# Moving the low halves of the weight split to GpSimd, and the third block of each stack to ScalarE's DMA queue

**Trace summary.** How to read it: one execution, slowest core, us unless ns; L and a number is a source line. 1 busy time by engine, 2 the same in 40 slices (tenths; PEclk the granted TensorE clock), 3 DMA queues, 4 the chain that set the end, 5 groups by cost and what they waited for, 6 DMA issues and landing times. The chain is left out here.

```text
span 872.4 us, 14507 instructions
## 1 busy us (share of the span) xinstructions
PE 757.7 (87%) x4969; PEld 667.7 (77%) x4969; DVE 528.7 (61%) x1260; ACT 354.8 (41%) x680; POOL 156.3 (18%) x172
## 2 busy tenths in 40 slices
PE   5969898895997889789799889888789799999998
PEld 1748777794886778679678678687779789999865
DVE  2848666754764775574586576563745344555676
ACT  3633553352353445244444334434344344444411
POOL 0213012012211201211211121101200001070330
PEclk9869998897999899989999999889899899999989
DMA  7973235425624543552562453357536687641143
GB/s 285 347 251 79 98 88 172 163 59 148 205 97 129 170 161 91 165 155 73 150 189 98 132 172 107 100 134 310 194 109 242 221 287 233 225 132 61 56 126 121
DMA packets 77293, 138.16 MB, mean 158 GB/s; under 512 B 11665, under 2 KB 47914, under 8 KB 74290
## 3 DMA queue, kind: packets, MB, share of 16 engines
q1 hardware_dynamic: 65426, 103.57, 38.3%
q0 software_dynamic: 6096, 28.32, 9.5%
q10 hardware_dynamic: 5712, 5.51, 1.8%
HBM read 62.37 MB, written 49.82 MB: 129 GB/s over the span
## 5 line engine op out<-in xcount | busy, mean ns | idle before, releaser
L1013 PE MATMUL ps_pv<-v_rows,att 128*128 128x96 f32 x1024 | 142.5, 286 | 27.4 <-ACT att L577 25.9
L1013 PEld LDWEIGHTS ps_pv<-v_rows,att 128*128 128x128 f32 x1024 | 133.6, 203 | 32.7 <-ACT att L577 24.9
L785 DVE TENSOR_REDUCE rowmax<-ps_s 128x2 f32<-128x512 f32 x128 | 87.8, 689 | 51.2 <-PE ps_s L965 50.3
L577 ACT ACTIVATE att<-ps_a 128x512 f32<-128x512 f32 x128 | 75.0, 592 | 90.8 <-PE ps_a L993 90.8
L993 PE MATMUL ps_a<-stacks 100*128 100x256 f32 x256 | 61.8, 325 | 32.8 <-issue 26.7
L908 PE MATMUL ps_mm<-early,xt_or_ght 128*128 128x512 f32 x172 | 78.9, 458 | 11.0 <-DVE xt_or_ght L714 6.7
L490 POOL TENSOR_TENSOR sq<-qkraw 128x512 f32<-128x512 f32 x28 | 29.9, 1069 | 304.2 <-ACT qkraw L550 304.2
L993 PEld LDWEIGHTS ps_a<-stacks 100*128 100x128 f32 x256 | 45.7, 204 | 48.1 <-issue 30.1
L1419 DVE CAST hid_hi<-hid_f 128x256 fp32r<-128x256 f32 x118 | 35.6, 301 | 74.7 <-ACT hid_f L1347 73.6
L583 ACT ACTIVATE half_split<-half_src 128x512 fp32r<-128x512 f32 x44 | 27.7, 630 | 108.1 <-DMA split_scratch<-half_split 103.9
L909 PE MATMUL ps_mm<-early,xt_or_ght 128*128 128x512 f32 x172 | 70.2, 408 | 0.0
(11 more groups left out here) (358 smaller groups left out, 1843.7 us busy)
## 6 DMA issues: line engine op xcount, KB each, us to landing
stacks<-group_T SPq DMA_DIRECT2D x384, 64.0 KB, 2.0
split_scratch<-half_split SPq DMA_DIRECT2D x44, 512.0 KB, 3.0
half_src<-in_e_w SPq DMA_DIRECT2D x40, 256.0 KB, 3.6
ring_late<-split_scratch POOLq DMA_DIRECT2D x9, 1024.0 KB, 5.6
early<-split_scratch POOLq DMA_DIRECT2D x7, 1024.0 KB, 5.1
y_scratch<-gh_tok SPq DMA_DIRECT2D x1, 6400.0 KB
early<-split_scratch SPq DMA_DIRECT2D x6, 1024.0 KB, 12.8
gh_tok<-slots_scratch SPq DMA_DIRECT2D x21, 256.0 KB, 2.6
```

The source lines that it names most:

```text
L577: act.activation(att[:, h % 4, :], b_a[h % 2][:], ACT.Exp).then_inc(a_exp, 1)
L785: dve.tensor_reduce(rowmax[:, (h // HG) % 2, :, h % HG], b_s[h % 2][:].rearrange("p (t k) -> p t k", t=TB), AX.X, ALU.max).then_inc(v_max, 1)
L1013: mm = pe.matmul(b_pv[:, o:o + PVW], att[:, h % 4, k * SEQ + t * P:k * SEQ + (t + 1) * P], v_rows[:, k, h * VW:h * VW + PVW], start=k == 0 ...
```

**Old kernel.**

| what | value |
|---|---|
| time, median of 3 runs | 875.7 us (875.43 to 876.02) |
| the profiled execution, its time / its span | 874.08 us / 872.4 us |
| TensorE (PE) busy | 757.7 us, 87% |
| VectorE (DVE) busy | 528.7 us, 61% |
| ScalarE (ACT) busy | 354.8 us, 41% |
| GpSimd (POOL) busy | 156.3 us, 18% |
| `half_lo` on VectorE, L780 | 44 times, 691 ns each |
| `half_hi` on ScalarE, L583 | 44 times, 630 ns each; 103.9 us idle before them, behind the store of `half_split` |
| square on GpSimd (L490), of as many elements as `half_lo` | 28 times, 1069 ns each |
| q/k/v matmul of 512 columns on TensorE, L909 | 172 times, mean 408 ns |
| DMAs that build stacks | 384, 64 KB each, 2.0 us from issue to landing |
| attention | from about 62 us to 620 us, some 74 us for a batch |

**Reference program.**

```python
xn = rms_norm(x, g_norm) * (1.0 + scale) + shift       # scale, shift = split(emb @ W_emb + b_emb)
q, k, v = (xn @ W_qkv) split into 16 heads of 32
q, k = rms_norm(q, g_q), rms_norm(k, g_k)
attn = softmax(einsum('bhqd,bhkd->bhqk', q, k) * d ** -0.5)
o = einsum('bhqk,bhkd->bhqd', attn, v)                 # back to (b, n, dim)
y = o + o @ W_out
h = y @ down_w + down_b                                # then the router, top 2 of 8 experts
out = x + experts(gelu(h)) @ up_w + gelu(y) @ core_w + biases
```

**Modification.** The subtraction `half_lo` goes from VectorE to GpSimd, whose program is now stepped like those of the others; the halves' steps are moved one or two later (1, 4, 7, ... become 3, 6, 9, ...). The four parts of `group_T` are laid out as q low, q high, k high, k low, so that the third block of a stack (q high, k high) lies in one piece; SyncE issues two DMAs for a stack and ScalarE the third, in its own program: four after the last copy of a batch, four at step 2, then one a step.

```diff
             def by_feature(g, part):
-                return group_T[:, g % 2, :].rearrange("p (a l n) -> p a l n", a=2, l=2)[:, :, part, :]
+                pieces = group_T[:, g % 2, :].rearrange("p (i n) -> p i n", i=4)
+                return pieces[:, 0:4:3, :] if part else pieces[:, 1:3, :]
...
+            def stack_free(eng, b, h):
+                eng.wait_ge(v_Tlo, NG * b + h // HG + 1)
+                if h >= 8:
+                    eng.wait_ge(e_ST, HEADS * b + h - 8 + 1)
+                elif b >= 1:
+                    eng.wait_ge(e_ST, HEADS * b)
+                    if h >= HG:
+                        eng.wait_ge(e_down, TB * b)
...
-            HALF_STEPS = [()] + [(1, 4, 7, 10, 13, 16, 19)] + [(1, 3, 6, 8, 11, 13, 16, 19)] * 2 + [(1, 4, 7, 10, 13, 16, 19)] * (NB - 5) + [()]
+            HALF_STEPS = [()] + [(3, 6, 9, 12, 15, 18, 20)] + [(3, 5, 8, 10, 13, 15, 18, 20)] * 2 + [(3, 6, 9, 12, 15, 18, 20)] * (NB - 5) + [()]
...
                 def build_stack(b, h):
+                    stack_free(sp, b, h)
                     g, j = h // HG, h % HG
...
-                    pieces = group_T[j * DH:(j + 1) * DH, g % 2, :].rearrange("p (a n) -> p a n", a=4).bitcast(F32)
-                    for r, src in enumerate((pieces[:, 0:4:2, :], pieces[:, 1:3, :], pieces[:, 0:4:3, :])):
+                    pieces = group_T[j * DH:(j + 1) * DH, g % 2, :].rearrange("p (i n) -> p i n", i=4).bitcast(F32)
+                    for r in range(2):
                         sp.dma_start(stacks[r * DH:(r + 1) * DH, h % 8, :].rearrange("p (a n) -> p a n", a=2).bitcast(F32),
-                                     src).then_inc(d_stack[h % 8], 16)
+                                     pieces[:, r:r + 3:2, :]).then_inc(d_stack[h % 8], 16)
...
+                def half_lo(u):
+                    pool.wait_ge(a_half, u + 1)
+                    pool.tensor_tensor(half_split[:, 1, :], half_src[:, u % 2, :], half_split[:, 0, :].bitcast(F32),
+                                       ALU.subtract).then_inc(p_half, 1)
...
                 for b in range(NB):
+                    for s in range(HEADS + LAG):
+                        if s < HEADS and s % HG == HG - 1:
+                            if b + 1 < NB:
+                                chunk(b + 1, s // HG)
+                            between(b, s // HG)
+                        if (b, s) in half_at:
+                            half_lo(half_at[b, s])
+                    if b >= 1:
+                        scatter(pool, b - 1)
...
+                def build_high(b, h):
+                    stack_free(act, b, h)
+                    j = h % HG
+                    act.dma_start(stacks[2 * DH:QW, h % 8, :].bitcast(F32),
+                                  group_T[j * DH:(j + 1) * DH, h // HG % 2, SEQ:3 * SEQ].bitcast(F32)).then_inc(d_stack[h % 8], 16)
...
+                        if s == 2:
+                            for h in range(HG, 2 * HG):
+                                build_high(b, h)
+                        if 2 * HG <= s + 2 < HEADS:
+                            build_high(b, s + 2)
                         if (b, s) in half_at:
                             half_hi(half_at[b, s])
...
                     act.activation(half_split[:, 0, :], b_a[0][:], ACT.Copy).then_inc(a_ghT, 1)
+                    if b + 1 < NB:
+                        for h in range(HG):
+                            build_high(b + 1, h)
...
-                        if (b, s - 1) in half_at:
-                            half_lo(half_at[b, s - 1])
```

More of the change, by code:

```diff
@@ L274, in adaln_moe_program @@
             e_core, v_core, e_ghT, a_ghT, v_ghT = sem("e_core"), sem("v_core"), sem("e_ghT"), sem("a_ghT"), sem("v_ghT")
-            d_half, a_half, v_half, d_split = [sem("d_half0"), sem("d_half1")], sem("a_half"), sem("v_half"), sem("d_split")
+            d_half, a_half, p_half, d_split = [sem("d_half0"), sem("d_half1")], sem("a_half"), sem("p_half"), sem("d_split")
             d_bias, p_bias = sem("d_bias"), sem("p_bias")
@@ L373, in load_half @@
                     if u >= 2:
-                        sp.wait_ge(v_half, u - 1)
+                        sp.wait_ge(p_half, u - 1)
                     sp.dma_start(half_src[:, u % 2, :], halves[u]).then_inc(d_half[u % 2], 16)
                 def store_half(u):
-                    sp.wait_ge(v_half, u + 1)
+                    sp.wait_ge(p_half, u + 1)
                     sp.dma_start(split_dram[:, u, :, :], half_split[:].bitcast(F32)).then_inc(d_split, 16)
                 def build_stack(b, h):
+                    stack_free(sp, b, h)
                     g, j = h // HG, h % HG
[L384 to L390, removed]
-                    pieces = group_T[j * DH:(j + 1) * DH, g % 2, :].rearrange("p (a n) -> p a n", a=4).bitcast(F32)
-                    for r, src in enumerate((pieces[:, 0:4:2, :], pieces[:, 1:3, :], pieces[:, 0:4:3, :])):
+                    pieces = group_T[j * DH:(j + 1) * DH, g % 2, :].rearrange("p (i n) -> p i n", i=4).bitcast(F32)
+                    for r in range(2):
                         sp.dma_start(stacks[r * DH:(r + 1) * DH, h % 8, :].rearrange("p (a n) -> p a n", a=2).bitcast(F32),
-                                     src).then_inc(d_stack[h % 8], 16)
+                                     pieces[:, r:r + 3:2, :]).then_inc(d_stack[h % 8], 16)
                 def store_ght(b):
@@ L482, in _ @@
                 g_b = gqk[:].unsqueeze(1).to_broadcast([P, HEADS, DH])
-                for b in range(NB):
[L484 to L501, removed]
@@ L502, in _, with chunk @@
-                for n in range(4):
-                    between(NB - 1, n)
-                scatter(pool, NB - 2)
+                def chunk(b, n):
+                    pool.wait_ge(a_mm, 6 * b + n + 1)
+                    if b >= 1:
+                        pool.wait_ge(v_ss, 4 * b + n - 1)
+                        pool.tensor_tensor(sq[:, n % 2, :], qkraw[:, b % 2, n, :], qkraw[:, b % 2, n, :], ALU.mult).then_inc(p_sq, 1)
+                    if n % 2 == 0:
+                        if b == 0:
+                            pool.wait_ge(v_ada, V_GAINS)
+                        else:
+                            pool.wait_ge(p_sq, 4 * (b - 1) + n + 1)
+                        q = qkraw[:, b % 2, n, :].rearrange("p (h d) -> p h d", d=DH)
+                        pool.tensor_tensor(q, q, g_b, ALU.mult).then_inc(p_gq, 1)
@@ new lines, in half_lo @@
+                def half_lo(u):
+                    pool.wait_ge(a_half, u + 1)
+                    pool.tensor_tensor(half_split[:, 1, :], half_src[:, u % 2, :], half_split[:, 0, :].bitcast(F32),
+                                       ALU.subtract).then_inc(p_half, 1)
+                for n in range(4):
+                    chunk(0, n)
+                for b in range(NB):
+                    for s in range(HEADS + LAG):
[5 more added lines that the diff above has]
+                            half_lo(half_at[b, s])
+                    if b >= 1:
+                        scatter(pool, b - 1)
@@ L607, in _ @@
                 load_table(ACT.Exp)
+                for h in range(HG):
+                    build_high(0, h)
                 for b in range(NB):
@@ L776, in norm @@
                                           ALU.mult).then_inc(v_norm, 1)
[L778 to L781, removed]
                 def row_max(b, h):
```

**After the run.** The kernel now needs 1.1% less time.

The changed kernel takes 866.42 us (median of 4, 859.88 to 869.07) against 875.86 us for the kernel before: a ratio of 0.9891, 95% interval 0.9845 to 0.9936. It is faster by about 9 us, or 1.1%, which is clear of noise; the forecast was a gain of 33 us.

A forecast was written before the change was run, and what follows sets the result against it. The prediction took TensorE to bound the attention, standing still early in six batches. From 875.7 us it took 34 for waits, added 6 for ScalarE's issues, took 5 for faster matmuls: 843 us, between 825 and 866.

The forecast's parts named there:

- The chain early in the batch: Early in six weight-splitting batches, SyncE's twelve issues (7.82 us), store, half_hi and half_lo leave TensorE idle 8.84 us before transposed scores.
- That ScalarE stays in the chain: half_hi still waits for the store, so a wait for the exponentials of some 3 us a batch, 18 in all, remains.
- the sum of what remains: Of 52.6 us of TensorE waits in the attention, 18 us were to remain, so 34 us gained.
- the 52.6: TensorE's attention waits the change can reach: 26.7 us in the chain before transposed scores plus 25.9 us for the exponentials.
- The gain of 5 us by the clock: Without the idle time some ten matmuls a batch, 0.63 us each, save 0.2 us or less: 5 us in all.
- GpSimd's `half_lo` at 1.07 us: GpSimd's subtraction at step 3 was to take about 1.07 us, by its same-size square, instead of 0.69.
- ScalarE's issues, 0.8 us a batch, 6 us lost: Four issues before the next batch's copies and four at step 2 delay TensorE about 0.8 us a batch, 6 in eight.
- The way to slower that the forecast named: ScalarE's issues block exponentials and copies for 83 us and the store wait only moves to ScalarE: about 885 us; slower 0.08.

**Why the gain was about a quarter of the forecast.**

Taken apart, with ScalarE issuing the third block of every stack in all four (time as a ratio to the kernel before, 95% interval in brackets):

| low halves on | old steps (1, 4, ..., 16, 19) | new steps (3, 6, ..., 18, 20) |
|---|---|---|
| VectorE | 0.977 (0.970 to 0.984) | 1.024 (1.018 to 1.031) |
| GpSimd | 0.966 (0.960 to 0.973) | 0.989 (0.985 to 0.994), the change |

**The main cause.** The change has three parts. ScalarE's issues (with the new layout and the new order of GpSimd's program) bring 2.3%. GpSimd at the old steps may bring about 1% more; the two intervals overlap, so that is not clear of noise. But the move of the steps gives back 2.3% of the time (0.966 to 0.989). `half_split` is a single buffer, so ScalarE waits in its program for the store of the half before. The new steps put the last two halves at 18 and 20, two steps apart instead of three (16 and 19), with ScalarE's last exponential behind the second. In all six batches TensorE waited there for 2.2 to 2.9 us, 15.9 us in sum, and behind such a wait some of its matmuls ran at 1.2 GHz (a granted clock of 0.50). With that one half alone moved behind the last exponential the kernel took 843.4 us, 0.9695 of the kernel before; with a second buffer for the halves, so that ScalarE waits only for the store before the last one, 831.2 us, 0.9552.

Point by point:

- *The chain early in the batch* (SyncE's twelve issues, the store, ScalarE's `half_hi`, VectorE's `half_lo`, the row maxima, TensorE) was read rightly. TensorE's idle time in front of the transposed scores fell from 8.84 us to 1.47 us in the batch that the forecast had read.
- *That ScalarE stays in the chain, with some 3 us a batch left, 18 in all,* was right for the early part of the batches: the changed kernel has there one main wait, of 1.48 to 3.84 us, in each of the six batches, 16.2 us in sum, for an exponential or for a copy of q and k.
- *The step that failed is the sum of what remains:* 18 us left of the 52.6, so 34 gained. TensorE's waits in front of the transposed scores, for the exponentials and for the copies of q and k were 53.7 us before and 50.7 after. The sum took the early wait for the only one. The new steps were in the diff, and the loop could have been worked out from the trace before: `half_hi` 0.63 us, `half_lo` about 1 us, a store of 3.0 us from issue to landing. In one batch of the changed kernel this loop took 5.0 us at the end of the batch (`half_hi` of step 18 at 312.49, of step 20 at 317.50), and ScalarE had been free for the second since 314.09, only 1.6 us after the first, as TensorE goes through the last steps fast. The waits of 15.9 us at the end of the batches were missing from the sum. It also counted all 26.7 us in front of the transposed scores as waits of the chain. Only two of those eight waits were long (9.48 and 8.84 us); the other six, 1.1 to 1.5 us each, stand in batches where the chain did not hold the scores. In the changed kernel all eight are that short, 11.4 us, so that much could never be gained. The other 7 us left are small waits, 3.4 us of them for copies behind ScalarE's issues.
- *The gain of 5 us by the clock* was in part spent again at the late place. TensorE's busy time fell by 3.1 us only: behind a wait of 2.75 us at the end of one batch the granted clock fell to 0.50. The mean granted clock went from 0.939 to 0.949 only; with the last half moved it was 0.963.
- *GpSimd's `half_lo` at 1.07 us* was too short: it takes 1.27 us against VectorE's 0.69, 1.84 times as long (1275 against 691 ns). The Trainium skill, GPSIMD Engine Reference, section 4.1 Engine selection, has elementwise operations with two inputs on GpSimd at about twice VectorE's time; the trace agrees roughly. The square from which 1.07 us was taken reads one tile twice, the subtraction reads two tiles. In the kernel before, the two operations on two operands that stand behind a square already took 1.28 and 1.27 us (rows below the list), so the price could have been read there; why the square is shorter was not tested. The 0.2 us are not what cost the time: with the halves on GpSimd at the old steps the subtraction takes the same 1.27 us, and no wait for an exponential was over 0.7 us.
- *ScalarE's issues, 0.8 us a batch, 6 us lost:* a loss of this kind shows, and is smaller in the changed kernel. Behind ScalarE's four issues of step 2, 2.44 us, TensorE waits 0.57 us for a copy in each of six batches, 3.4 us in all; with the steps left where they were it is 1.64 us, 9.9 in all. That is less than the issues are worth: with SyncE issuing all three blocks again, the kernel was slower by 2.2% of the time (1.011 against 0.989), so the issues are worth more on ScalarE than on SyncE, where they stand in front of the stores. The way to slower that the forecast named, issues that block the exponentials for 83 us, fell with this. Its 885 us also doesn't follow from its own words: nearly half of 83 us is some 40, so about 30 us of gain must have been taken off, which is not little.

GpSimd's rows in the kernel before (start, duration, what):

```profile
275.09 1.04 POOL L490 TENSOR_TENSOR sq<-qkraw 128x512 f32<-128x512 f32 x1 [16.32 <-ACT qkraw L550]
276.20 1.28 POOL L497 TENSOR_TENSOR qkraw<-qkraw,gqk 128x512 f32<-128x512 f32 x1
277.45 1.27 POOL L464 TENSOR_TENSOR resid<-resid,bias_out 128x512 f32<-128x512 f32 x1
```

With the halves on GpSimd and the steps left where they were, the kernel took 844.4 us, 0.9664 of the kernel before, a gain of 3.4%; the forecast of 843 against 875.7 us is one of 3.7%. It had in effect forecast the change without the part that moved the steps, but that agreement is partly luck. In that kernel the three kinds of waits fell by 18.7 us (53.7 to 35.0), not by 34, while TensorE's busy time fell by 20.6 us (757.7 to 737.1), where the clock was to give 5. The two errors nearly cancel.

What stays open is which of the waits at the old steps with GpSimd (17.6 us in front of the transposed scores, with 4.5 and 4.6 us in the two batches that have a half at steps 1 and 3) could be had beside the gain at the end of the batch. No set of steps that joins both was run.

**What to carry to other kernels.**

When an operation with a wait for a DMA stands in an in-order engine's program, moving it by a step changes which operation stands behind the wait. For each new place write down the period of the buffer's loop (here high half, low half, issue, landing: about 5 us) and the time between two uses at that place, where the other engines are at their fastest, and not at the average. If the loop is longer, a second buffer, even one borrowed from a tile that is idle at the time, can be worth more than a better place: here it gave 0.955 of the time, against 0.989 with the new steps, 0.970 with the last half moved and 0.966 with the old steps. The last two intervals overlap with its own.

**What the runs showed of the hardware.**

- In these rows an issue of a stack's block held SyncE for 0.65 to 0.74 us (eight in 5.43 us, twelve in 7.82 and 8.82), and ScalarE for 0.5 to 0.6 us with the block in one piece (four in 2.44 us, single ones 0.51 to 0.54). What stood behind the issues in the same program was late: with all three blocks on SyncE a store left 1.39 us after its data was ready, and behind four issues of ScalarE a copy came so late that TensorE waited 0.57 us.
- Waits of TensorE differed in what followed them: one of 1.48 us had a next matmul of 0.50 us, one of 3.03 us at the same place had several of 0.63 us behind it, at a granted clock of 0.50. The granted clock had two levels, 1.00 and 0.50: of 2800 stretches of 0.2 us in the attention of the changed kernel, 2496 were at 1.00, 278 at 0.50 and 26 in between. The Trainium skill, TensorE: Matmul & The Clock Gate, Part 1: The HAM clock gate, names two states, 1.2 and 2.4 GHz; the traces agree.
